# A layer of FFN, linear attention and FFN: causal attention in sub-chunks of 64 tokens, and new instruction orders

## The edit

A step now covers 256 tokens (two chunks) and forms scores only inside sub-chunks of 64 tokens: a score product has 64 keys, 64 queries of two heads side by side as 128 columns, and the two sub-chunks of a chunk go to the two halves of the array's columns. A values product has 64 keys and 64 columns. States are kept for every 64 tokens, 15 in place of 7, so `key_value_products` forms the sums of whole chunks and again those of their first halves. All masks are on VectorE; the copy by ScalarE and the mask by GpSimd of three chunks are gone. The first layer norm takes its reciprocal root from one `pow` on GpSimd per pair of tiles, in place of a root on ScalarE and steps of VectorE. The factor `O_UP` moves from `normalise` into `copy_rden`. PSUM banks and the orders of PE, DVE, ACT and POOL are laid out anew, in the FFN stages too: `down(0)` comes after `gate(4)` and `up(4)`, and some constants are built later. The number of idle warm-up matmuls goes from 19 + 2 + 4 to 14 + 3 + 4.

```diff
+SC_BANK = ((3, 4, 5, 6), (3, 4, 1, 2), (6, 7, 4, 5), (4, 5, 2, 3))
+NUM_BANK = ((6, 7), (0, 1), (4, 5), (0, 1))
...
+STEPS = 4
+COPIED = ()
+MASKED = tuple(s for s in range(STEPS) if s not in COPIED)
+
+PAST_ADDS = (1, 4, 8, 11)
+
+WARM = (14, 3)
...
-        scores = sb("scores", [P, 2, 4, KE, 2, P])
-        state = sb("state", [P, N_CH - 1, KE, 2, D])
+        scores = sb("scores", [P, 2, 4, KE, 2, 2, SUB])
+        state = sb("state", [P, 2 * N_CH - 1, KE, 2, D])
...
+            def first_pow(b, i):
+                pair = slice(2 * i, 2 * i + 2)
+                pool.wait_ge(pool_consts_ready, 1)
+                pool.wait_ge(first_var, 2 * b + i + 1)
+                nc.gpsimd.tensor_tensor(rstd[:, pair], var_eps[:, pair], minus_half[:, pair],
+                                        ALU.pow).then_inc(first_rstd, 1)
...
-            def add_states(b, h):
-
-                pool.wait_ge(ku_masked, b * 2 + (h + 1))
-                for m in range(1 + 3 * h, 4 + 3 * h):
-                    if m > 1:
-                        pool.wait_ge(state_done, b * N_ADD + m - 1)
-                    nc.gpsimd.tensor_tensor(state[:, m], state[:, m], state[:, m - 1], ALU.add).then_inc(state_done, 1)
+            def add_to(own, past):
+                nc.gpsimd.tensor_tensor(own, own, past, ALU.add).then_inc(state_done, 1)
+
+            def middle(n):
+                return state[:, 2 * n]
+
+            def after(n):
+                return state[:, 2 * n + 1]
+
+            def add_first_states(b):
+
+                at = b * N_ADD
+                pool.wait_ge(ku_masked, b * 2 + 1)
+                add_to(middle(1), after(0))
+                add_to(after(1), after(0))
+                pool.wait_ge(state_done, at + 2)
+                add_to(after(2), after(1))
+                pool.wait_ge(state_done, at + 3)
+                add_to(state[:, 4:7:2], state[:, 3:6:2])
+                add_to(after(3), after(2))
+
+            def add_second_states(b):
+
+                at = b * N_ADD
+                pool.wait_ge(ku_masked, b * 2 + 2)
+                pool.wait_ge(state_done, at + 5)
+                add_to(middle(4), after(3))
+                add_to(after(4), after(3))
+                pool.wait_ge(state_done, at + 7)
+                add_to(middle(5), after(4))
+                add_to(after(5), after(4))
+                pool.wait_ge(state_done, at + 9)
+                add_to(after(6), after(5))
+                pool.wait_ge(state_done, at + 10)
+                add_to(state[:, 12:15:2], state[:, 11:14:2])
...
-            def root_of(b, i):
-
-                pair = slice(2 * i, 2 * i + 2)
-                act.wait_ge(first_var, 2 * b + i + 1)
-                nc.scalar.activation(root[:, pair], var_eps[:, pair], ACT.Sqrt).then_inc(first_root, 1)
...
-            def mask_low(b, n):
-                dve.wait_ge(s_done, b * N_CH + (n + 1))
-                if n > 1:
-                    dve.wait_ge(pv_done, b * N_CH + (n - 1))
-                nc.vector.tensor_tensor(half_scores(n, 0), pair_of_banks(SC_BANK[n], 0),
-                                        causal[:, :].unsqueeze(1).unsqueeze(1).broadcast_to([P, 2, 4, P]),
+            def mask_low(b, s):
+                dve.wait_ge(s_done, b * STEPS + (s + 1))
+                if s > 1:
+                    dve.wait_ge(pv_done, b * STEPS + s - 1)
+                nc.vector.tensor_tensor(half_scores(s, 0), pair_of_banks(SC_BANK[s], 0), all_masks(),
                                         ALU.mult).then_inc(low_masked, 1)
 
-            def mask_high(b, n):
-                dve.wait_ge(s_done, b * N_CH + (n + 1))
-                if n > 1:
-                    dve.wait_ge(pv_done, b * N_CH + (n - 1))
-                nc.vector.tensor_tensor(half_scores(n, 2), pair_of_banks(SC_BANK[n], 2),
-                                        causal[:, :].unsqueeze(1).unsqueeze(1).broadcast_to([P, 2, 4, P]),
+            def mask_high(b, s):
+                dve.wait_ge(s_done, b * STEPS + (s + 1))
+                if s > 1:
+                    dve.wait_ge(pv_done, b * STEPS + s - 1)
+                nc.vector.tensor_tensor(half_scores(s, 2), pair_of_banks(SC_BANK[s], 2), all_masks(),
                                         ALU.mult).then_inc(high_masked, 1)
...
-                own_n = T - h
+                own_n = 2 * T - h
...
+                nc.vector.tensor_tensor(by_sub_chunk(o32[:, :, n % 2, :] if split else oT[:, :, tok]),
+                                        numerators(n), by_sub_chunk(rden[:, n % T]), ALU.mult).then_inc(o_done, 1)
...
-                            col, at = f * P + QUAD * g, (c * KE + f) * QUAD
+                            col, at = f * P + QUAD * g, ((2 * c + 1) * KE + f) * QUAD
+                            nc.tensor.matmul(ps[rows, ST_BANK[h], at:at + QUAD],
+                                             k_tok[:, c, col:col + QUAD], v_pair(h, c, f, g),
+                                             start=(c == 0 and f == 0), stop=True, skip_group_check=True)
+                for c in range(T):
+                    for f in range(KE):
+                        for g in range(4):
+                            rows = slice(QUAD * g, QUAD * g + QUAD)
+                            col, at = f * P + QUAD * g, (2 * c * KE + f) * QUAD
                             last = nc.tensor.matmul(ps[rows, ST_BANK[h], at:at + QUAD],
-                                                    k_tok[:, c, col:col + QUAD], v_pair(h, c, f, g),
-                                                    start=(c == 0 and f == 0), stop=True, skip_group_check=True)
+                                                    k_tok[0:SUB, c, col:col + QUAD], v_pair(h, c, f, g)[0:SUB],
+                                                    start=False, stop=True, skip_group_check=True)
                 last.then_inc(ku_done, 1)
 
-            def score(b, n):
-                h, tok = chunk(n)
-                if n % T == 0:
+            def tokens_of(s, c, j):
+
+                first = (s % 2) * PAIR + c * P + j * SUB
+                return slice(first, first + SUB)
+
+            def score(b, s):
+                h = s // 2
+                if s % 2 == 0:
                     pe.wait_ge(even_q_done, b * 4 + (2 * h + 2))
                     pe.wait_ge(odd_q_done, b * 4 + (2 * h + 2))
                     pe.wait_ge(kq_done, b * N_PROJ + (4 * h + 4))
                 for f in range(KE):
-                    for g in range(4):
-                        rows = slice(QUAD * g, QUAD * g + QUAD)
-                        last = nc.tensor.matmul(ps[:, SC_BANK[n][g], f * PAIR:f * PAIR + PAIR],
-                                                kT[rows, h, f, tok], qz[rows, h, f, :, tok],
-                                                start=True, stop=True)
+                    for c in range(2):
+                        at = (f * 2 + c) * 2 * SUB
+                        for g in range(4):
+                            rows = slice(QUAD * g, QUAD * g + QUAD)
+                            for j in range(2):
+                                tok = tokens_of(s, c, j)
+                                last = nc.tensor.matmul(ps[SUB * j:SUB * j + SUB, SC_BANK[s][g], at:at + 2 * SUB],
+                                                        kT[rows, h, f, tok], qz[rows, h, f, :, tok],
+                                                        start=True, stop=True)
                 last.then_inc(s_done, 1)
 
-            def past_and_values(b, n):
-                h, tok = chunk(n)
-                pe.wait_ge(low_masked, b * N_CH + (n + 1))
-                if n in COPIED:
-                    pe.wait_ge(copy_masked, b * len(COPIED) + COPIED.index(n) + 1)
+            def past(b, s):
+
+                h = s // 2
+                pe.wait_ge(ku_masked, b * 2 + (h + 1))
+                pe.wait_ge(state_done, b * N_ADD + PAST_ADDS[s])
+                for f in range(KE):
+                    for c in range(2):
+                        n = 2 * s + c
+                        at = (f * 2 + c) * SUB
+                        for j in range(2):
+                            if n == j == 0:
+                                continue
+                            tok = tokens_of(s, c, j)
+                            first = f == 0 and (c == 0 or (s == 0 and j == 0))
+                            for g in range(4):
+                                rows = slice(QUAD * g, QUAD * g + QUAD)
+                                nc.tensor.matmul(ps[rows, NUM_BANK[s][j], at:at + SUB],
+                                                 state[rows, 2 * n - 1 + j, f].rearrange("p v e -> p (v e)"),
+                                                 qT[rows, h, f, tok], start=first, stop=False, skip_group_check=True)
+
+            def values(b, s):
+
+                h = s // 2
+                pe.wait_ge(low_masked, b * STEPS + (s + 1))
+                if s in COPIED:
+                    pe.wait_ge(copy_masked, b * len(COPIED) + COPIED.index(s) + 1)
```

(125 more changed lines are left out.)

633 lines of the change are left out of this document (247 added, 386 removed).

## The computation

```
x: (8, 1024, 256); one sequence per core; 16 heads of D = 16; hidden size 768
x = x + 0.5 * ffn(layernorm(x))
x = x + attn(layernorm(x))
x = x + 0.5 * ffn(layernorm(x))          # same FFN weights

ffn:  h = silu(x @ wg.T) * (x @ wu.T);  h @ wd.T      # int weights / 127
attn: q, k, v = split(x @ qkv_w + qkv_b)
      q' = elu(q) + 1;  k' = elu(k) + 1
      context_l = q'_l @ sum_{m<=l} k'_m v_m^T         # causal, per head
      norm_l    = q'_l . sum_{m<=l} k'_m
      (context / (norm + 1e-6)) @ out_w + out_b
```

## The kernel as it stood

| what | value |
|---|---|
| median of 3 runs | 140.59 us (140.26 to 140.82) |
| the profiled execution: its time, its span | 140.82 us, 139.0 us |
| TensorE matmul (PE) busy | 126.8 us, 91% of the span, 1299 matmuls |
| VectorE (DVE) busy | 110.5 us, 79% |
| ScalarE (ACT) busy | 70.8 us, 51% |
| GpSimd (POOL) busy | 73.3 us, 53% |
| chain that ended last | PE 67%, DMA 9%, DVE 7%, ACT 6% |
| granted TensorE clock, by core | 0.970 to 0.986 of full speed |

### One profiled run, no edit

The page is one execution under the profiler, slowest core; times in us unless marked ns, Lnnn a source line. Parts: engine busy times, 40 slices in busy tenths (PEclk is TensorE's granted clock), DMA queues, the critical chain, the costliest instruction groups (busy, mean ns, idle before and its releaser), DMA issues.

```text
span 139.0 us, 3376 instructions; the slowest of 8 cores (136.5 to 139.0 us)
## 1 busy us (share of the span) xinstructions
PE 126.8 (91%) x1299; PEld 79.3 (57%) x1299; DVE 110.5 (79%) x244; ACT 70.8 (51%) x127; POOL 73.3 (53%) x88
## 2 busy tenths in 40 slices
PE   6999969989997999899999999979899999999940
PEld 2345346645565656545677867757554575556720
DVE  6985399699996797984969998779746889989840
ACT  4185615477549469768796204440444374344300
POOL 2000737924794579669669848862194632363000
PEclk9999989999999999999999999999999999999995
DMA  4799870000000000000000000000000000003031
GB/s 132 152 294 275 245 246 21 0 0 0 0 0 2 5 2 0 0 5 0 5 0 5 2 5 5 0 5 0 5 0 0 0 0 5 0 19 132 0 117 55
DMA packets 4837, 6.04 MB, mean 43 GB/s; under 512 B 464, under 2 KB 3792, under 8 KB 4816
## 3 DMA queue, kind: packets, MB, share of 16 engines
q1 hardware_dynamic: 4816, 5.77, 14.5%
HBM read 4.72 MB, written 1.05 MB: 42 GB/s over the span
## 4 chain that ended last, share of the span: by engine, by line
PE 67%; DMA 9%; DVE 7%; ACT 6%; SPq 3%; issue 3%; POOL 1%; DVEq 0%; ACTq 0%; POOLq 0%
PE ps L1242 22%; PE ps L1311 11%; PE ps L1332 11%; DMA wd<-w_down 9%; PE ps L1439 6%; PE ps L1466 6%; PE ps L1460 3%; DVE xT L858 2%; PE ps L1260 2%; PE ps L1392 2%; PE ps L1346 1%; ACT elu_e L545 1%; ACT elu_e L550 1%; SPq L304 1%; DVE wd L724 1%
## 5 line engine op out<-in xcount | busy, mean ns | idle before, releaser
L401 POOL TENSOR_TENSOR hT<-h,hT 128x512 f16<-128x512 f32 x19 | 23.6, 1245 | 34.1 <-ACT hT L527 33.7
L520 ACT ACTIVATE silu<-ps 128x512 f32<-128x512 f32 x24 | 14.3, 594 | 18.8 <-PE ps L1311 17.5
L1311 PE MATMUL ps<-xT,wg 128*128 128x512 f16 x92 | 23.8, 382 | 0.0
L1242 PE MATMUL ps<-xT,wu 128*128 128x512 f16 x92 | 23.8, 381 | 0.0
L1332 PE MATMUL ps<-wd,hT 128*128 128x256 f16 x168 | 21.6, 274 | 1.9 <-DVE wd L724 1.4
L1332 PEld LDWEIGHTS ps<-wd,hT 128*128 128x128 f16 x168 | 16.4, 98 | 8.2 <-issue 2.0
L869 DVE SCALAR_TENSOR_TENSOR h<-ps,silu 128x512 f32<-128x512 f32 x23 | 15.6, 686 | 5.2 <-PE ps L1242 3.4
L527 ACT ACTIVATE hT<-h 128x512 f16<-128x512 f32 x23 | 14.3, 626 | 8.0 <-DVE h L869 8.0
L1242 PEld LDWEIGHTS ps<-xT,wu 128*128 128x128 f16 x92 | 9.1, 98 | 9.5 <-issue 0.6
L1311 PEld LDWEIGHTS ps<-xT,wg 128*128 128x128 f16 x92 | 9.0, 98 | 8.3 <-issue 0.5
L1242 PE MATMUL ps<-xT,wqkv 128*128 128x512 f16 x48 | 11.5, 379 | 0.7 <-DVE xT L858 0.7
(11 more groups left out here) (124 smaller groups left out, 227.2 us busy)
## 6 DMA issues: line engine op xcount, KB each, us to landing
xr<-x SPq DMA_DIRECT2D x4, 256.0 KB, 7.2
wg<-w_gate SPq DMA_DIRECT2D x3, 256.0 KB, 7.1
wu<-w_up SPq DMA_DIRECT2D x3, 256.0 KB, 8.1
wd<-w_down SPq DMA_DIRECT2D x1, 768.0 KB, 12.0
wqkv<-w_qkv SPq DMA_DIRECT2D x1, 768.0 KB, 10.3
out<-xr SPq DMA_DIRECT2D x3, 256.0 KB, 2.3
wo<-w_out SPq DMA_DIRECT2D x1, 256.0 KB, 10.3
out<-xr SPq DMA_DIRECT2D x2, 128.0 KB, 3.9
```

The costliest lines, as they stand in the source:

```text
L401: nc.gpsimd.tensor_tensor(hT16[:, s // KF, s % KF, 1, :], h32[:, n % 2, :], hT16[:, s // KF, s % KF, 0, :], ALU.subtract).then_inc(h_lo_do ...
L520: nc.scalar.activation(silu[:, n % 2, :], ps[:, GATE_BANK[n], :], ACT.Silu, scale=W_SCALE / XN_UP).then_inc(silu_done, 1)
L1242: last = nc.tensor.matmul(dst, stationary, moving, start=(i == 0), stop=(i == len(terms) - 1))
L1311: last = nc.tensor.matmul(ps[:, GATE_BANK[n], :], stationary, moving, start=(i == 0), stop=(i == len(terms) - 1))
```

## Forecast, written ahead of the run

The prediction took TensorE to bound the kernel where the change acts, through the cost of its small float32 groups. Its terms summed as 140.6 - 3.2 - 1 - 1 = 135.4 us, range 132.0 to 139.3 us.

## On the chip

Change in run time: -0.72%.

The changed kernel takes 140.03 us (median of 8 runs) against 140.76 us for the kernel before on the same chip. The ratio is 0.9928, with a 95% interval of 0.9908 to 0.9948: faster by about 0.7% or 1.0 us, where 5.2 us had been forecast. Ratios are taken from executions in which neither half of the chip's cores ran at a lower granted clock than the other; of the experiment with half of the values products only one of six was such, so it has no ratio with an interval and is read by its trace.

A forecast was written before the change was run, and what follows sets the result against it.

The forecast's parts named there:

- TensorE gains about 3.2 us: Attention stage: scores 4.3 us and values 0.9 us less, past states unchanged, key-value products 2.0 us more.
- The reading of 14 ns per matmul: Small float32 groups on TensorE: each matmul with its weight load costs about 14 ns, used to price the added records.
- Removes short stalls, estimated at 1 us: VectorE loses five of 13 masks, removing short TensorE stalls at score and normalise waits, estimated at 1 us.
- At the start ... I take 1 us off: Stretch 12 to 25 us: more gate and up products before the first down product cut 1.4 us TensorE idle by 1 us.
- The tail stays: End of the kernel: no change in time was forecast.
- The strongest counter-case: TensorE's queue, not its columns, sets the pace at 19 ns per instruction: about 147 us; chance of slower 0.14.

## Review

### Why the prediction was wrong

The main cause, stated outright: the change needs about twice as many instructions for the same attention, and TensorE runs out of them. Its program comes in packets of 16384 bytes, some 254 matmuls and weight loads apart by the places of the gaps, and in the attention stage these packets came no faster than about one per 3.3 to 4 us. The changed kernel loses 1.8 to 2.9 us per core (mean 2.5 us) there in gaps inside groups of products, where no wait stands in the program; every such gap above 0.1 us, 43 on eight cores, ends 2.2 to 2.9 us after a packet has started, and the kernel before has none. The kernel before with its attention products merely cut in two, the same columns in 496 more matmul records, took 143.93 us for 140.92 us, a ratio of 1.0243 (1.0121 to 1.0366), with 1.9 us more of gaps and 1.0 us more in the groups. With four idle products put ahead of the largest gap, 0.9 us of added work, the gap shrank from 1.1 to 1.7 us to at most 0.7 us, and the time to the last product did not grow. The second cause is the tail, which grew by 1.6 us because the decision for a branch had moved behind the last work.

- **"TensorE gains about 3.2 us" in the attention stage: the work was sized well, the supply was missed.** Without its gaps, the work of the profiled core fell by 3.5 us: scores from 8.6 to 5.0 us, values from 7.9 to 6.6 us, past states from 4.1 to 4.2 us, key-value products from 1.3 to 2.65 us (forecast: 4.3 and 0.9 us less, nothing, 2.0 us more). The forecast had counted 256 records of key-value products and 656 added records in all; there are 240, and 636 more than before. The step that failed is that the doubled number of instructions was charged as work alone and nothing was put down for their supply. The gaps gave 2.5 us back, and three products of zeros for the clock, with a short wait for the copy of k by ScalarE, another 0.9 us. The reading of 14 ns per matmul was fair for a group, 12 to 15 ns in the values, but it is no price that could be paid without end. Before, one block of instructions lasted 5 to 8 us because long products stood between the small ones.
- **"Removes short stalls, estimated at 1 us": they went, and did not show.** The three stalls of 0.16, 0.60 and 0.57 us of the kernel before are gone, 1.3 us. Put together, 3.5 + 1.3 - 2.5 - 0.9 gives 1.4 us, and from the transposes of k to the last product 1.3 us were measured (75.72 to 74.45 us, mean of eight cores), where the forecast had 4.2 us.
- **"At the start ... I take 1 us off": the step held, undersized; it was 1.9 us** (57.46 to 55.55 us to the transposes of k, mean of eight cores). The wait of 1.4 us for the weights of the down product went, as forecast, and so did shorter waits of 0.5, 0.3 and 0.7 us behind it; the first transposes come 0.65 us later.
- **"The tail stays": it grew by 1.6 us, the second step that failed.** The decision whether the second, float32 program is needed moved behind the last residuals, and TensorE can only then take its branch past that program. From its last product to the end it is 5.00 us before and 6.58 us after. With the decision moved one step forward alone this fell to 5.4 us, while it stayed at 6.5 to 6.7 us in three other variants of the changed kernel on the same chip. The change named this move nowhere in words; it stands in the order of VectorE.
- **The strongest counter-case had the right mechanism at a wrong price.** It let the queue of TensorE set the pace, charged half of 25 us for the added instructions, took 6 us of columns off and came to 147 us. What it charged was the average rate of one stretch (19 ns per instruction), which was no limit at all: TensorE ran 577 matmuls and loads in the same 8 us afterwards, 14 ns each. The supply of one packet per 3.8 us is about 15 ns per instruction, so it costs only where the small products stand close, and 2.5 us of gaps came of it.
- **The slowest core.** The end of the last product came 3.2 us sooner in the mean of eight cores, but on the slowest only 1.9 us (133.70 to 131.78 us). The kernel before needed 75.6 to 76.2 us on every core from the transposes of k to the last product, the changed one 73.5 to 75.6 us, and the metric takes the worst. Its gaps differ from core to core (1.8 to 2.9 us), and the core with 75.6 us is the one whose clock was at the lower level for part of the attention stage (granted clock 0.96). 3.2 less 1.6 us of tail makes 1.6 us in the mean span; 0.7% or 1.0 us is left in the time.

The Trainium skill, "Runtime: NRT & Kernel Launch", section "Instruction fetch mechanics", states that an engine's program is refilled in blocks of 16 KiB, 256 instructions each, that the sequencer fetches the next one while it runs the current, and that this is hidden because instructions are issued more slowly than they are fetched. The traces agree on the size of the block and disagree on the hiding: at 14 ns per matmul or weight load, the changed kernel stood still at the borders of blocks for 2.5 us per core, and here the measurement decides. The same section says that a taken branch whose target is not at hand forces a fetch before execution goes on; the trace agrees, as a packet of 16384 bytes started at 134.9 us and TensorE closed at 138.0 us, with its last product ended at 131.78 us and the decision taken at 133.0 us.

What stays open: what starts a fetch. When 64 small products were left out of the changed kernel (0.7 us of work, one block of instructions), the time from the transposes of k to the last product was 75.9 us, for 75.4 us of the changed kernel on the same chip with only its decision moved. One fetch then began only when TensorE had run dry, the gap there grew to 1.7 to 2.4 us, and behind it the clock fell to its lower level on seven of eight cores. How much a gap costs through the clock that falls behind it was not measured by itself. The same holds for the values products of half the columns, where the kernel took 0.9986 of the time before: there the clock fell on five cores, and the three others show a gain of about 0.8 us.

### What to carry to other kernels

Cutting products into smaller ones that share the array halves the columns and doubles the instructions. Before doing it, count matmuls and weight loads per microsecond over stretches of several hundred instructions: under some 14 to 15 ns each, as here (one block per 3.3 to 4 us), the fetch of the program becomes the limit, and gaps marked "issue" appear inside groups at equal distances in instructions. Long products between groups of small ones then cost nothing, as the four products of zeros did, and the columns of small products cost little: 32 in place of 64 in all 512 records of the values gained about 0.8 us on cores at the full clock (75.3 to 74.5 us from the transposes of k to the last product), and 256 records of 64 columns, the same columns in all, another 2.8 us (71.6 us, on another chip). Compare such runs by the granted clock of the stage as well, since a gap of TensorE can be followed by a lower clock. And a decision that a branch waits for belongs before the last work, not behind it.

### What the runs showed of the hardware

- The time of a small float32 group (64 rows by 32 columns of the array) is set here by its records more than by its columns: 128 records took 1.5 to 1.9 us with 64 columns each and 1.3 to 1.5 us with 32, and 64 records with 64 columns each 0.86 us. But in the form of the kernel before (128 rows by 32 columns of the array), 32 records of 128 columns and 64 records of 64 columns both took about 1.0 us.
- Packets of 16384 bytes of the instruction queue took 0.9 to 1.5 us each in the attention stage, yet followed each other no closer than 3.2 us; the period is thus not the transfer alone. A TensorE that had run dry went on 2.2 to 2.9 us after the start of a packet, 1.2 to 1.6 us after the end of its transfer, in all 43 gaps of the changed kernel.
- The granted clock fell behind large gaps in the attention stage, on one core of eight in the changed kernel, on five with the values products of half the columns (gaps of 1.8 us) and on seven with 64 products left out (1.7 to 2.4 us). Cores with gaps as large kept the full clock, so that the gap alone doesn't decide it.
- The last store landed 1.8 to 2.2 us after its issue (eight cores) when the decision came behind the residuals, and 3.2 to 4.3 us when it came before them, and the engines' branches with it. That the branches are the reason was not tested by itself.
